# Attention groups of query tiles 15-g and g, with the projection and the product at fixed places in each group

### Which function is being tuned?

```python
# per sequence: x is [2048, 1024]; 16 heads; a query/key is 64 plain + 32 rotary columns
q = concat([h @ Wq, rope(h @ Wqr)]);  lat = h @ Wkvd          # h = layernorm(x)
k = concat([lat @ Wku, rope(h @ Wkr)]);  v = lat @ Wvu
s = where(causal, q @ k.T / sqrt(96), -inf)
e = exp(s - max(s));  y = (e / (sum(e) + exp(lobo_log))) @ v
x = x + y @ Wo
# feed-forward: rows rounded to 8 bits, weights rounded to {-1, 0, 1} by their mean magnitude
sc = 1 / mean(|w|);  wq = clip(round(w * sc), -1, 1) / sc     # three weights of 4M elements
x = x + bitlinear(silu(bitlinear(h2, w_gate)) * bitlinear(h2, w_up), w_down)
```

### What does the change do?

A group is now tiles 15-g and g, in the order big A (15-g, first head), small A (g), big B (second head), small B: 17 key blocks a head in every group, six score pieces. The next pair's projection stays behind the second unit, which is now small A; the product of the group before stays at the group's end, with the spreading of the reciprocal now ahead of it. ScalarE's copy of the spread reciprocal moves to the next group's start. Weights go by 1024-column pieces in both stages, one in even groups and two in odd ones. In stage 0 VectorE takes the magnitudes and GpSimd adds them up (ScalarE did both); in both stages GpSimd's weight work now stands between the sum of the denominators and the split of their reciprocal.

```diff
@@ order of units and slots
-                u.i, u.hd = u.n // 2, u.n % 2
+                u.hd, u.r = n4 // 2, 1 - n4 % 2
+                u.i = 15 - Gl % 8 if u.r else Gl % 8
...
+    def pieces_of(Gl):
+        a = 3 * (Gl // 2) + Gl % 2
+        return range(a, a + 1 + Gl % 2) if 0 <= Gl < NG else range(0)
@@ sync
+                def load_weights(Gl):
+                    for c in pieces_of(Gl):
+                        if s == 0:
+                            need(sync, w_abs, c - 3)
+                        else:
+                            need(sync, t_q, c - 3)
+                        sync.dma_start(
+                            out=wr[c % 4][:], in_=weight_piece(c)).then_inc(
+                                (w_in if s == 0 else t_in)[c % 4], 16)
...
+                        if n4 == 2:
+                            load_weights(Gl + 1)
@@ tensor
+                        if n4 == 3 and 1 <= Gl <= NG:
+                            slot, waits = pv_slot[Gg - 1]
+                            hold_for(waits)
+                            tensor.wait_ge(d_hl, Gg)
+                            reciprocals(Gl - 1, 1024 * slot + 512)
+                            for b in range(4):
+                                tensor.wait_ge(p_T[b], 16 * Gg)
+                            pv(Gl - 1, 1024 * slot)
                         if n4 == 1 and Gl < NG - 8:
...
-                        if n4 == 3 and Gl >= 1:
...
-                            pv(Gl - 1, 1024 * slot)
-                            tensor.wait_ge(d_hl, Gg)
-                            reciprocals(Gl - 1, 1024 * slot + 512)
@@ vector
+                def magnitude(c):
+                    w = wr[c % 4][:].bitcast(U32)
+                    vector.wait_ge(w_in[c % 4], 16 * (c // 4 + 1))
+                    vector.tensor_scalar(
+                        out=w, in0=w, scalar1=0x7fffffff, scalar2=None,
+                        op0=ALU.bitwise_and).then_inc(w_pos, 1)
...
+                        if n4 == 1 and 1 <= Gl <= NG:
+                            b = (Gl - 1) % 2
+                            vector.wait_ge(d_sum, Gg)
+                            vector.reciprocal(rec[b][:],
+                                              dsum[b][:]).then_inc(d_rec, 1)
+                        if n4 % 2 == 1:
+                            x = n4 // 2
+                            if s == 0:
+                                for c in pieces_of(Gl)[x:x + 1]:
+                                    magnitude(c)
+                            else:
+                                for c in pieces_of(Gl - 1)[x:x + 1]:
+                                    ternary(c)
@@ scalar
-                        if n4 == 3 and Gl >= 1:
-                            o = 1024 * pv_slot[Gg - 1][0] + 512
-                            scalar.wait_ge(r_ps, Gg)
-                            need(scalar, at_sb, Gg - 1)
+                        if n4 == 0 and Gl >= 2:
+                            o = 1024 * pv_slot[Gg - 2][0] + 512
+                            scalar.wait_ge(r_ps, Gg - 1)
+                            need(scalar, at_sb, Gg - 2)
                             scalar.copy(out=Rs[:],
...
-                            scalar.activation(
-                                out=wst[stat % 2][:], in_=wst[stat % 2][:],
-                                func=AF.Abs,
@@ gpsimd
+                def sum_of_magnitudes(c):
...
+                    gpsimd.wait_ge(w_pos, c + 1)
...
+                    gpsimd.tensor_tensor(acc[:], acc[:], w[:],
+                                         ALU.add).then_inc(w_abs, 1)
+
+                def rounded(c):
+                    wi = c // 32
+                    w = wr[c % 4]
+                    gpsimd.wait_ge(t_in[c % 4], 16 * (c // 4 + 1))
+                    gown.count(gpsimd.tensor_scalar(
+                        out=w[:], in0=w[:], scalar1=sw[:, wi:wi + 1],
+                        scalar2=MAGIC, op0=ALU.mult, op1=ALU.add))
+                    gown.settle(gpsimd)
+                    gpsimd.tensor_scalar(
+                        out=w[:], in0=w[:], scalar1=MAGIC, scalar2=1.0,
+                        op0=ALU.subtract, op1=ALU.min).then_inc(t_c, 1)
+
                 for Gl in range(NG + 1):
...
+                        gpsimd.wait_ge(s_exp, unit(Gl - 1, 3).last)
...
+                            dsum[b][:, 2:4], dsum[b][:, 2:4], den[b][:, 4:6],
+                            ALU.add).then_inc(d_sum, 1)
...
+                    if s == 0:
+                        for c in pieces_of(Gl - 1):
+                            sum_of_magnitudes(c)
+                    else:
+                        for c in pieces_of(Gl):
+                            rounded(c)
+                    if Gl >= 1:
                         gpsimd.wait_ge(d_rec, Gg)
...
                         gpsimd.tensor_tensor(l3, rb, h3,
                                              ALU.subtract).then_inc(d_hl, 1)
-                    if s == 1:
-                        for x in range(ternary_count(Gl)):
...
```

More of the change, by code:

```diff
@@ L13 @@
 FP8 = mybir.dt.float8e4
+U32 = mybir.dt.uint32
 AF = mybir.ActivationFunctionType
@@ L389, in _ @@
                 if s == 1:
[L390 to L394, removed]
                     vector.wait_ge(w_sum, 1)
@@ L516, in build_program @@
     npiece = 0
-    for Gg in range(SEQ * NG + SEQ):
-        sq, Gl = divmod(Gg, NG + 1)
+    for Gg in range(SEQ * (NG + 2)):
+        sq, Gl = divmod(Gg, NG + 2)
         if Gl == 0:
@@ L536, in build_program @@
                 units.append(u)
+            if n4 == 3 and 1 <= Gl <= NG:
+                g = NG * sq + Gl - 1
+                pv_slot[g] = (ring, hold[ring])
+                hold[ring] = (("at", g + 1),)
+                ring = (ring + 1) % 4
             if n4 == 1 and Gl < NG - 8:
@@ L559, in weight_piece @@
     def weight_piece(c):
[L561 to L568, removed]
+        wi, a = divmod(c, 32)
+        w = d[("wgT", "wuT", "wdT")[wi]]
+        k, off = divmod(1024 * a, w.shape[1])
+        return w.rearrange("(k p) n -> p k n", p=128)[:, k, off:off + 1024]
+    def pieces_of(Gl):
+        a = 3 * (Gl // 2) + Gl % 2
+        return range(a, a + 1 + Gl % 2) if 0 <= Gl < NG else range(0)
     def stage_attention(s):
         sc = ExitStack()
-        Pb = [sb("P%d_%d" % (s, b), [128, T], BF16, sc) for b in range(4)]
-        PT = [[sb("PT%d_%d%d" % (s, b, h), [128, NST * 256], BF16, sc)
+        Pb = [sb("P%d_%d" % (s, b), [128, 1024 if b % 2 else T], BF16, sc)
+              for b in range(4)]
+        PT = [[sb("PT%d_%d%d" % (s, b, h), [128, 24 * 128], BF16, sc)
                for h in range(2)] for b in range(2)]
-        PT4 = [[PT[b][h][:].rearrange("p (r j q) -> p r j q", r=2, q=128)
-                for h in range(2)] for b in range(2)]
         nm = sb("nm%d" % s, [128, 8], F32, sc)
         nmt = sb("nmt%d" % s, [128, 4], F32, sc)
-        den = [sb("den%d_%d" % (s, b), [128, 8], F32, sc) for b in range(2)]
+        den = [sb("den%d_%d" % (s, b), [128, 6], F32, sc) for b in range(2)]
         dsum = [sb("dsum%d_%d" % (s, b), [128, 4], F32, sc) for b in range(2)]
@@ L585, in stage_attention @@
         atb = [sb("atb%d_%d" % (s, b), [128, 256], BF16, sc) for b in range(2)]
+        wr = [sb("wr%d_%d" % (s, b), [128, 1024], F32, sc) for b in range(4)]
         if s == 0:
-            wst = [sb("wst%d" % b, [128, 2048], F32, sc) for b in range(2)]
+            acc = sb("wacc", [128, 1024], F32, sc)
         else:
-            wr = [sb("wr%d" % b, [128, 1024], F32, sc) for b in range(4)]
             w8 = [sb("w8o%d" % b, [128, 1024], FP8, sc) for b in range(3)]
@@ L619, in _ @@
                             sync.dma_start(
[L620 to L632, removed]
@@ L633, in _ @@
-                        if s == 1 and n4 == 0:
-                            for x in range(ternary_count(Gl)):
[L635 to L649, removed]
+                                out=attnT_scr[s, p].rearrange(
+                                    "p (i q) -> p i q", q=128)[
+                                        :, g:16 - g:15 - 2 * g, :],
+                                in_=atb[Gl % 2][:].rearrange(
+                                    "p (r q) -> p r q", r=2)).then_inc(
+                                        at_out[Gl % 2], 16)
@@ L650, in _ @@
+                        if n4 == 2:
+                            load_weights(Gl + 1)
+                        if s == 1 and n4 == 3:
+                            for c in pieces_of(Gl - 1):
+                                wi, a = divmod(c, 32)
+                                sync.wait_ge(t_q, c + 1)
                                 sync.dma_start(
@@ L689, in pv @@
                     p, g = divmod(Gl, 8)
-                    J = 2 * g + 2
-                    for j in range(J):
-                        r0 = 1 if j == J - 1 else 0
+                    for j in range(16 - g):
                         for hd in range(2):
                             a = E * j + 64 * (2 * p + hd)
[L695 to L701, removed]
```

(126 more changed lines are left out.)

61 lines of the change are left out of this document (12 added, 49 removed).

### Where does the old version spend its time?

How to read it: one execution, slowest core, us unless ns; L and a number is a source line. 1 busy time by engine, 2 the same in 40 slices (tenths; PEclk the granted TensorE clock), 3 DMA queues, 4 the chain that set the end, 5 groups by cost and what they waited for, 6 DMA issues and landing times. The chain is left out here.

```text
span 3499.9 us, 43307 instructions; the slowest of 8 cores (3482.6 to 3499.9 us)
## 1 busy us (share of the span) xinstructions
PE 2655.9 (76%) x12930; PEld 1180.6 (34%) x12930; DVE 1831.1 (52%) x2870; ACT 1177.3 (34%) x2190; POOL 680.5 (19%) x672
## 2 busy tenths in 40 slices
PE   2666666666556666656664299999999999999998
PEld 1233322333222222222222144444444444444443
DVE  3355455554544566555665255555555555555553
ACT  1366565566523444444444111111111111111110
POOL 1101111111003666666666200000000000000000
PEclk9977778777578778777775599999999999999999
DMA  8477787766864767777777812222122222222221
GB/s 235 107 172 166 164 175 174 166 151 161 214 147 91 166 163 179 163 168 166 171 170 165 248 43 58 58 61 61 47 56 61 61 61 55 57 58 61 61 52 42
DMA packets 910179, 422.99 MB, mean 121 GB/s; under 512 B 818176, under 2 KB 873600, under 8 KB 904832
## 3 DMA queue, kind: packets, MB, share of 16 engines
q1 hardware_dynamic: 909952, 420.23, 51.2%
HBM read 187.32 MB, written 39.85 MB: 65 GB/s over the span
## 5 line engine op out<-in xcount | busy, mean ns | idle before, releaser
L827 ACT ACTIVATE P<-S,nm 128x1024 bf16<-128x1024 f32 (+7 forms) x768 | 660.7, 866 | 590.3 <-DVE nm L772 340.5
L767 DVE TENSOR_REDUCE nmt<-S 128x1 f32<-128x1024 f32 (+7 forms) x512 | 487.6, 984 | 129.2 <-PE S L677 97.7
L677 PE MATMUL S<-KT,QT 128*128 128x512 bf16 (+3 forms) x1280 | 403.4, 416 | 194.9 <-ACT P L827 135.7
L1046 PE MATMUL psG<-w8g,xqT 128*128 128x512 fp8e4 x2048 | 464.7, 380 | 48.2 <-DMA xqT<-xq 36.0
L1046 PE MATMUL psU<-w8u,xqT 128*128 128x512 fp8e4 x2048 | 462.8, 379 | 13.3 <-DVE gup L1147 13.3
L1064 PE MATMUL psD<-w8d,gqT 128*128 128x512 fp8e4 x2048 | 448.7, 380 | 11.7 <-DMA gqT<-gupq 11.7
L1087 ACT ACTIVATE gates<-psG,fg 128x1024 f32<-128x1024 f32 x128 | 142.9, 1116 | 929.2 <-PE psG L1046 928.8
L695 PE MATMUL S<-PT,V 128*64 128x256 bf16 (+1 forms) x2304 | 191.4, 326 | 251.1 <-ACT P L827 177.4
L1147 DVE TENSOR_TENSOR gup<-psU,gates 128x1024 f32<-128x1024 f32 x128 | 156.6, 1223 | 429.8 <-PE psU L1046 429.8
L193 PE MATMUL S<-hT,wqb 128*128 128x512 bf16 x1024 | 357.8, 513 | 5.5 <-DVE QT L209 5.5
L900 POOL TENSOR_SCALAR wr<-wr 128x1024 f32<-128x1024 f32 x96 | 351.7, 3663 | 15.4 <-POOL wr L896 13.0
(11 more groups left out here) (85 smaller groups left out, 2203.5 us busy)
## 6 DMA issues: line engine op xcount, KB each, us to landing
xb<-x SPq DMA_DIRECT2D x32, 512.0 KB, 5.6
wq<-wqp SPq DMA_DIRECT2D x16, 1024.0 KB, 6.1
wst<-wgT SPq DMA_DIRECT2D x16, 1024.0 KB, 6.2
wst<-wuT SPq DMA_DIRECT2D x16, 1024.0 KB, 6.6
wst<-wdT SPq DMA_DIRECT2D x16, 1024.0 KB, 6.1
wr<-wgT SPq DMA_DIRECT2D x32, 512.0 KB, 4.9
wr<-wuT SPq DMA_DIRECT2D x32, 512.0 KB, 5.5
wr<-wdT SPq DMA_DIRECT2D x32, 512.0 KB, 5.2
```

The source lines that it names most:

```text
L677: mm = tensor.matmul(out=S[:, o + b:o + b + ww], lhsT=q[:, 128 * u.i:128 * u.i + 128], rhs=kt[:, col + b:col + b + ww], start=True, stop=n ...
L767: vown.count(vector.tensor_reduce(out=nmt[:, h + x:h + x + 1], in_=S[:, o:o + w], axis=AX.X, op=ALU.max, negate=True))
L827: scalar.activation(out=Pb[n4][:, c0:c0 + w], in_=S[:, 1024 * slot:1024 * slot + w], func=AF.Exp, bias=nm[:, U % 8:U % 8 + 1], accum_out=d ...
L1046: mm = tensor.matmul(out=ps[:, 512 * n:512 * (n + 1)], lhsT=xqT[t % 2][:, 128 * k: 128 * k + 128], rhs=wsb[:, a:a + 512], start=(k == 0), ...
```

### What were the times without the change?

| | |
|---|---|
| median of 3 runs | 3507.07 us |
| the profiled execution, and its span on the slowest core | 3501.48 us, 3499.9 us |
| attention stage 0, by its exponentials (64 groups) | from between 140 and 180 us to between 900 and 940 us |
| attention stage 1 (64 groups) | from between 1150 and 1190 us to between 1940 and 1980 us |
| busy over the span: TensorE, VectorE, ScalarE, GpSimd | 76%, 52%, 34%, 19% |

### Did it help?

The kernel now needs 7.6% more time.

The changed kernel takes 3769.85 us (median of 4 runs, 3767.15 to 3788.35) against 3509.52 us before: ratio 1.0757, 95% interval 1.0712 to 1.0801. It is 260 us slower.

A forecast was written before the change was run, and what follows sets the result against it. No engine was full; waiting in order was taken to hold the attention stages. Stage 0 saving 50 us and stage 1 losing some 85 gave net 35 us slower: 3540 us, range 3390 to 3635.

The forecast's parts named there:

- the gain of stage 0: Stage 0, with equal half groups and ScalarE's magnitudes shed, should fall to about 715 us, 50 saved.
- the stall in stage 1: Odd groups of stage 1: two weight pieces delay GpSimd's split, 16.5 us a group; stage 864 us, some 85 lost.
- the start of the chain: Odd groups of stage 1: two pieces take 9.7 us after a start some 2 us in; reciprocals not before 14.
- The 10.5 it was given: Even group of stage 1: about 10.5 us, making 27 us for two groups with the odd one's 16.5.
- The base of stage 1: Time before the change: each attention stage about 770 us, 12 us a group.
- slightly slower: Whole kernel: net 35 us slower, at 3540 us.
- two half groups take 11 us: Both stages: half groups, projection in one and product in the other, take about 11 us where nothing else holds them.
- The magnitudes moved to VectorE: Stage 0: ScalarE sheds its magnitudes, counted within the 50 us saved there.
- The other side: Both stages: even group finds everything ready, repays the odd stall; about 11 us a group, 3380 us; over 2% faster: 0.31.
- the bound of 9 to 10 us a group: Both attention stages: the DMA share of 0.71 to 0.77 would bound a group at some 9 to 10 us.

### Why was the prediction wrong?

The main cause of the 260 us: GpSimd's weight work was put between the sum of the denominators and the split of their reciprocal, for which TensorE waits at each group's end. In stage 1 that wait rose from 64 to 288 us. With nothing but this work put back behind the split, the changed kernel took 3485.7 us, 284 us less and 0.8% less than the kernel before. The same order put alone into the kernel before, where the weights' loads are issued later, raised it from 3503.5 to 3941 us.

The prediction was 3540 us: 50 us gained in stage 0, 85 lost in stage 1. Measured are 89 us lost by the end of stage 0 and 179 more by the end of stage 1. Two steps failed, the gain of stage 0 and the size of the stall in stage 1.

- **The stall in stage 1: right in kind, wrong in size.** The prediction saw that two weight pieces in odd groups (9.7 us) would delay the split, and gave an odd group 16.5 us and an even one 10.5. Measured are 18.0 and 14.3, so 32.3 for two instead of 27. The term that was mis-sized is the start of the chain: it had the rounding begin 2 us into the group, with the sum, and left out the load. In the odd groups the first piece begins 5.3 us after the sum on average, when its load lands. TensorE stood 9.3 us a time (288 us in 31 waits), against the 5 that lie between 14 and 9 us into a group. Without the stall two groups took 23.0 us, where the prediction had 22. Most of the excess lies in the even group: TensorE hardly waited for the split in it, yet it took 14.3 us, and still 12.7 with the rounding put behind the split. The 10.5 it was given had no run behind it.
- **The base of stage 1 was misread.** Both stages were given 12 us a group. Stage 1 took 13.6 before: it was taken to begin at 1150 us or later, but its first exponential is at 1085.6. By the right base, the predicted 13.5 would have been no loss at all, while the measured 16.1 is 160 to 180 us of loss. So the forecast of "slightly slower" was not a near miss of the right sum. (Its stage of 864 us is also 94 over its own base of 770, not 85.)
- **Stage 0: the wrong sign.** It was to gain 50 us and lost 89. The step that failed is that two half groups take 11 us because nothing else holds them. The projection takes the ring's slot that held the product of two groups before, and VectorE empties it only behind both maxima and the minimum of big A; TensorE waited 149 us for that in the stage. So the projection and the maxima of a half group, meant to run beside each other, lay in series. With the slot emptied between A's two maxima, stage 0 went from 13.5 to 12.3 us a group; in that run the granted clock rose too, from 0.74 to 0.82, and the projection's eight matmuls took 1.0 us less, so the slot's own share is open.
- **The magnitudes moved to VectorE were counted as work taken off ScalarE only.** They waited 94 us for their loads between 190 and 840 us, ahead of B's maxima in VectorE's order, and GpSimd's sums stretched VectorE's minimum from 0.16 to 0.83 us on average. Without any weight work in stage 0 it ran at 11.7 us a group. These 1.8 us and the 1.1 of the slot emptied early overlap; how they add up in stage 0 alone was not separated further.
- **The other side.** The rival reading was 3380 us: the even group finds everything ready and repays the stall of the odd one, so that both stages run at about 11 us a group. The stall was not repaid. But once it was taken away, the same groups came to that pace: with the rounding behind the split, the slot emptied early and the weights' loads half a group earlier, they run at 10.9 us in both stages and the kernel took 3312 us, 6% less than before. The loads are part of that: without the earlier loads the kernel took 3450 and 3460 us. In stage 0 of the fastest kernel the DMA share is 0.95, so the bound of 9 to 10 us a group that the prediction worked out from the DMA share is near.

### What carries over to other kernels?

When helper work is moved onto an engine that also hands on a short link of the main chain, write down for that engine, in program order, when each input lands and who waits behind each output; here an operation of 1 us stood behind 9.7 us of work and some 5 us of waiting for a load. Put the link first and the bulk behind it. In a ring of slots, ask of each slot who empties it and behind what that engine stands, also where the slot's new user is not the main chain; and when one wait is taken out, look which comes next before calling the stage bound.

### What did the runs show of the hardware?

- A VectorE operation with two inputs in SBUF can stand still while GpSimd works on SBUF. In the kernel after, 54 minima of two columns (128x1) began beside one of GpSimd's sums of 1024 columns: each ended with that sum (511.58 and 511.57 us in the group shown), after 1.60 us on average, where the 152 with no long GpSimd operation beside them took 0.16 us. The profile counts this as busy time. The Trainium skill, "SBUF — State Buffer", section "SBUF: two separate sides", says that VectorE and GpSimd share a pair of ports that one of them holds for a whole instruction, also against a VectorE operation with two SBUF inputs. For the sum the trace agrees, and shows that an operation on 128x1 is hit as well. For GpSimd's pass of subtract and minimum (3.6 us) it does not: there the hold ends 1.05 us after the pass begins. In the run with the weight work behind the split, the 28 minima that began in the first 0.86 us of such a pass all ended at that point, and the 47 that began after 0.9 us took 0.16 us. One of each:

```profile
1498.05 3.84 POOL L888 TENSOR_SCALAR wr<-wr 128x1024 f32<-128x1024 f32 x1 [0.16 <-POOL wr L884]
...
1499.47 0.16 DVE L766 TENSOR_TENSOR nm<-nmt 128x1 f32<-128x1 f32 x1
...
1510.68 3.62 POOL L888 TENSOR_SCALAR wr<-wr 128x1024 f32<-128x1024 f32 x1 [0.16 <-DMA wr<-wuT]
...
1510.87 0.86 DVE L766 TENSOR_TENSOR nm<-nmt 128x1 f32<-128x1 f32 x1
```

- GpSimd's two passes over the same 128x1024 piece differ threefold: multiply and add 1.1 to 1.2 us, subtract and minimum 3.6, before the change and after it. The Trainium skill, "Perfetto Trace Analysis", section "GPSIMD Engine Instruction", advises to time GpSimd by the spacing of starts rather than by the reported durations. Here both agree: starts of successive pieces are 4.89 us apart (1694.19 and 1699.08), and the two durations, 1.12 and 3.63, add to 4.75.
